# Up projection moved into the next step's first output projection, and softmax inverses sent through device memory

**Profiler page.** How to read it: one execution, slowest core, us unless ns; L and a number is a source line. 1 busy time by engine, 2 the same in 40 slices (tenths; PEclk the granted TensorE clock), 3 DMA queues, 4 the chain that set the end, 5 groups by cost and what they waited for, 6 DMA issues and landing times.

```text
span 3861.8 us, 128502 instructions
## 1 busy us (share of the span) xinstructions
PE 3715.6 (96%) x45209; PEld 2413.1 (62%) x45209; DVE 2210.2 (57%) x7648; ACT 2397.9 (62%) x6846; POOL 1482.7 (38%) x4039
## 2 busy tenths in 40 slices
PE   8999999999999999999999999999999999999997
PEld 6666666666666666666666666666666666566664
DVE  4555565565565565555555655655655655555554
ACT  2666656666566666666666666666666666566664
POOL 3343333343343443433433433434433434334333
PEclk9999999999999999999999999999999999999998
DMA  4111111111111111111111111111111111111110
GB/s 153 43 37 35 35 52 35 35 46 35 42 45 36 35 38 49 35 35 40 40 42 35 46 35 35 52 35 35 43 44 35 41 40 35 42 46 35 35 41 28
DMA packets 103417, 161.76 MB, mean 42 GB/s; under 512 B 14081, under 2 KB 46849, under 8 KB 102738
## 3 DMA queue, kind: packets, MB, share of 16 engines
q1 hardware_dynamic: 102738, 153.05, 12.2%
HBM read 84.31 MB, written 34.64 MB: 31 GB/s over the span
## 4 chain that ended last, share of the span: by engine, by line
PE 91%; ACT 4%; issue 4%; ACTq 0%; POOL 0%; DMA 0%; DVE 0%; POOLq 0%; SPq 0%; DVEq 0%
PE d_bank L920 23%; PE pt_bank L1009 13%; PE d_bank L928 12%; PE s_bank L952 9%; PE d_bank L924 9%; PE pv_bank L1038 9%; PE d_bank L931 4%; PE d_bank L913 3%; PE pv_bank L1041 3%; PE d_bank L938 3%; ACT probs L558 2%; PE pt_bank L1019 1%; PE d_bank L935 1%; ACT ht L536 1%; ACT kw L550 1%
## 5 line engine op out<-in xcount | busy, mean ns | idle before, releaser
L621 ACT ACTIVATE pts<-pt_bank 128x512 f32<-128x512 f32 (+1 forms) x1024 | 594.9, 581 | 1219.0 <-PE pt_bank L1009 1207.5
L920 PE MATMUL d_bank<-ht,wqkv 128*128 128x256 f32 x4160 | 1093.8, 384 | 1.3 <-issue 1.3
L491 POOL TENSOR_SCALAR_AFFINE_SELECT pts<-pts 128x256 f32<-128x256 f32 x896 | 366.2, 409 | 1810.9 <-ACT pts L621 1810.9
L558 ACT ACTIVATE probs<-probs,negm 128x272 f32<-128x272 f32 (+1 forms) x2052 | 1035.4, 507 | 0.7 <-DVE negm L765 0.6
L747 DVE COPY_PREDICATED s_bank<-beyond,s_bank 128x512 f32<-128x512 int8 x448 | 311.9, 696 | 1152.8 <-PE s_bank L952 1152.8
L920 PEld LDWEIGHTS d_bank<-ht,wqkv 128*128 128x128 f32 x4160 | 714.3, 191 | 171.3 <-issue 84.7
L765 DVE CUSTOM_DVE_ANT_0 probs<-s_bank,mask_none 128x272 f32<-128x272 f32 x1664 | 637.3, 437 | 56.9
L1009 PEld LDWEIGHTS pt_bank<-ident,probs 128*128 128x128 f32 x3968 | 470.6, 141 | 315.7 <-issue 206.2
L1009 PE MATMUL pt_bank<-ident,probs 128*128 128x128 f32 x3968 | 619.7, 277 | 26.7 <-issue 17.9
L493 POOL TENSOR_SCALAR_AFFINE_SELECT pts<-pts 128x256 f32<-128x256 f32 x1024 | 438.3, 428 | 276.0 <-ACT pts L621 276.0
L924 PE MATMUL d_bank<-wqkv,ht 128*128 128x512 f32 x1032 | 529.8, 606 | 0.0
(11 more groups left out here) (100 smaller groups left out, 3791.7 us busy)
## 6 DMA issues: line engine op xcount, KB each, us to landing
xin<-in_x SPq DMA_DIRECT2D x66, 512.0 KB, 4.8
x<-in_x SPq DMA_DIRECT2D x66, 512.0 KB, 3.7
out<-x SPq DMA_DIRECT2D x66, 512.0 KB, 2.8
kw<-kw SPq DMA_DIRECT2D x64, 512.0 KB, 4.2
gab<-scr_g SPq DMA_DIRECT2D x8, 512.0 KB, 4.4
wqkv<-in_w_qkv_t SPq DMA_DIRECT2D x1, 3072.0 KB, 20.9
wo<-in_wmod SPq DMA_DIRECT2D x1, 1024.0 KB, 5.4
x<-in_wmod SPq DMA_DIRECT2D x1, 1024.0 KB, 7.6
```

The costliest lines, as they stand in the source:

```text
L491: pool.affine_select(out=pair[:, :, FAR, :], in_=pair[:, :, DIAG, :], compare_op=ALU.is_ge, fill=0.0, base=-1, pattern=[[0, 2], [-1, P]], ...
L558: act.activation(probs[:, h, lo:KEPT], probs[:, h, lo:KEPT], ACT.Exp, scale=-1.0, bias=negm[:, tile, h:h + 1], accum_out=sums[:, tile, h:h ...
L621: act.activation(pts[:, h:h + 2, lo:3, :], pt_bank[:, :].rearrange("p (a b n) -> p a b n", a=2, b=2)[:, :, lo - 1:2, :], ACT.Copy).then_in ...
L920: return pe.matmul(bk[:, gi * CH:(gi + 1) * CH], wqkv[:, k, col:col + P], ht[:, par, k, :], start=k == 0, stop=k == KD - 1)
```

**Old kernel.**

- median of three runs: 3866.16 us (3853.53 to 3867.83)
- profiled execution: 3863.52 us, span 3861.8 us, granted TensorE clock 0.991
- busy TensorE / weight loads / VectorE / ScalarE / GpSimd: 3715.6 (96%) / 2413.1 / 2210.2 / 2397.9 / 1482.7 us
- chain that ended last: PE 91%, ACT 4%, issue 4%
- of it by line: probabilities' transposes (L1009) 13%, inverses' transposes (L1019) 1%
- issue to landing of 512 KB DMAs: out 2.8 us, x 3.7 us, kw 4.2 us, xin 4.8 us

**Task.**

```python
mod = (_silu(L0_c) @ L0_wmod).reshape(L0_c.shape[0], 6, 1, -1)
sa, ca, ga, sb, cb, gb = (mod[:, i] for i in range(6))
ga = (2 * (ga >= 0) - 1) * jnp.maximum(jnp.abs(ga), 0.25)
gb = (2 * (gb >= 0) - 1) * jnp.maximum(jnp.abs(gb), 0.25)
h = _layernorm(x) * (1 + ca) + sa
x = x + ga * attention(h, w_qkv, w_out)     # softmax(scores) @ values, then @ w_out.T
h = _layernorm(x) * (1 + cb) + sb
s = jnp.einsum('btd,dm->btm', h, Win) + bin_
a = jax.nn.relu(s[..., None] * W1 + b1)
g = jnp.einsum('btmh,mh->btm', a, W2) + b2
x = x + gb * (jnp.einsum('btm,md->btd', g, Wout) + bout)
```

**Patch.** The up projection (UP, with the copy of its result and the eight ReLU and accumulate steps behind it) leaves the end of a step and stands between the second and the third atom of the next step's OP0. The other dense products change places and banks accordingly. The two transposes of the repeated inverses are gone: VectorE inverts, turns blocks of 32 x 32, and the sync engine writes eight rows of 128 inverses to device memory (four DMAs), waits for them, and reads them back, repeated over 32 partitions (four DMAs), into `rts`, which `normalize` reads. These DMAs stand in the sync engine's program behind the value rows of the prefix; those of the third and fourth quad stand behind the store of the output rows and the load of the next ones.

```diff
-DENSE = [("OP0", 4, 86), ("QK0", 8, 43), ("QK1", 4, 43), ("G", 1, 53), ("QK1", 4, 43), ("OP1", 2, 86), ("DN0", 1, 86),
-         ("OP1", 2, 86), ("V1", 2, 86), ("DN1", 1, 86), ("V1", 2, 86), ("QK2", 4, 43), ("T1a", 1, 44), ("QK2", 4, 43),
-         ("V2", 2, 86), ("T1b", 1, 44), ("V2", 2, 86), ("QK3", 2, 43), ("T2a", 1, 44), ("QK3", 3, 43), ("T2b", 1, 44),
-         ("QK3", 3, 43), ("UP", 4, 43)]
-
-BANKS = (("OP0", "QK1", "DN0", "V1", "T1a", "V2", "T2a", "T2b"), ("QK0", "G", "OP1", "DN1", "QK2", "T1b", "QK3", "UP"))
+DENSE = [("OP0", 2, 86), ("UP", 4, 43), ("OP0", 2, 86), ("QK0", 8, 43), ("QK1", 8, 43), ("OP1", 2, 86), ("G", 1, 53),
+         ("OP1", 2, 86), ("V1", 2, 86), ("DN0", 1, 86), ("V1", 2, 86), ("QK2", 2, 43), ("DN1", 1, 86), ("QK2", 3, 43),
+         ("T1a", 1, 44), ("QK2", 3, 43), ("V2", 2, 86), ("T1b", 1, 44), ("V2", 2, 86), ("QK3", 2, 43), ("T2a", 1, 44),
+         ("QK3", 3, 43), ("T2b", 1, 44), ("QK3", 3, 43)]
+
+BANKS = (("OP0", "QK1", "G", "V1", "DN1", "T1a", "V2", "T2a", "T2b"), ("UP", "QK0", "OP1", "DN0", "QK2", "T1b", "QK3"))
...
-    return {0: 44, 1: 33 if i % 8 == 1 else 0, 2: 44, 3: 103 + (195 if i % 8 == 3 else 0)}[i % 4]
+    return {0: 44, 1: 11 if i % 8 == 1 else 0, 2: 44, 3: 103 + (195 if i % 8 == 3 else 0)}[i % 4]
...
-RELU_AT = [0, 1, 1, 2, 3, 4, 5, 5]
-ACC_AT = [1, 2, 2, 4, 4, 5, 6, 6]
-SUMS = ("OP0", "DN0", "OP1", "DN1")
+RELU_AT = [3, 3, 4, 5, 5, 6, 7, 8]
+ACC_AT = [4, 4, 5, 6, 6, 8, 8, 9]
+SUMS = ("OP0", "OP1", "DN0", "DN1")
...
+            def spread_inverse(s, q):
+
+                turned, written = sp.to_reg(s.n(QUADS, q + 1 + CREDIT_RR)), sp.to_reg(s.n(64 * QUADS, 64 * q + 64))
+                sp.wait_ge(rr_ready, turned)
+                for b in range(4):
+                    sp.dma_start(scr_r[q % 2, :, b * DH:(b + 1) * DH], rinvt[b * DH:b * DH + 8, q % 2, :]).then_inc(rr_out, 16)
+                sp.wait_ge(rr_out, written)
+                for j in range(4):
+                    row = scr_r[q % 2, :, :].rearrange("(g j) t -> j g t", j=4)[j:j + 1, :, :]
+                    sp.dma_start(rts[j * DH:(j + 1) * DH, q % 2, :, :], row.to_broadcast([DH, 2, P])).then_inc(rts_in[q % 2], 16)
...
+                spread_inverse(s, 0)
+                spread_inverse(s, 1)
                 sp.wait_ge(add_done, summed)
                 sp.dma_start(out_rows[bass.ds(rows_out, CH), :].rearrange("(t p) d -> p t d", p=P),
                              x2[:, s.k, :, :]).then_inc(stored[s.k], 16)
                 sp.wait_ge(stored[s.k], left)
                 sp.dma_start(x2[:, s.k, :, :], x_rows[bass.ds(rows0, CH), :].rearrange("(t p) d -> p t d", p=P)).then_inc(res_loaded[s.k], 16)
+                spread_inverse(s, 2)
+
+                spread_inverse(s, 3)
...
-                act.wait_ge(o_ready, s.n(QUADS, m + CREDIT_O))
-                act.activation(tails[:, :], pt_bank[:, 0:3 * P], ACT.Copy).then_inc(pt_free, 1)
+                act.wait_ge(pv_ready, s.n(QUADS, m + CREDIT_PV))
+                act.activation(tails[:, :], pt_bank[:, 0:P], ACT.Copy).then_inc(pt_free, 1)
...
-                dve.wait_ge(pt_ready, s.turn("P", q) + 1)
-                dve.reciprocal(rinv[:, :], sums[:, tile, h:h + 8]).then_inc(rr_ready, 1)
-                dve.wait_ge(rr_ready, s.n(2 * QUADS, 2 * q + 1 + CREDIT_RR))
-                dve.tensor_copy(rrep[:, :, :], rinv[:, :].unsqueeze(2).to_broadcast([P, 8, DH])).then_inc(rr_ready, 1)
+                dve.reciprocal(rinv[:, q % 2, 0:8], sums[:, tile, h:h + 8]).then_inc(inverted, 1)
+                wait_apart(dve, (inverted, s.n(QUADS, q + 1)))
+                dve.transpose(rinvt[:, q % 2, :], rinv[:, q % 2, :]).then_inc(rr_ready, 1)
 
             def normalize(s, m):
 
                 tile, half = (1, 1) if m == 0 else divmod(m - 1, 2)
+                dve.wait_ge(rts_in[(m + 1) % 2], s.n(64 * (QUADS // 2), 64 * ((m + 1) // 2)) + CREDIT_IN * ((m + 1) % 2))
                 dve.wait_ge(pv_ready, s.n(QUADS, m + 1 + CREDIT_PV))
                 dve.tensor_tensor(ot[:, tile, 2 * half:2 * half + 2, :].rearrange("p g n -> p (g n)"),
-                                  pv_bank[:, half * 2 * P:(half + 1) * 2 * P], tails[:, P:3 * P], ALU.mult).then_inc(o_ready, 1)
+                                  pv_bank[:, half * 2 * P:(half + 1) * 2 * P],
+                                  rts[:, (m + 1) % 2, :, :].rearrange("p g n -> p (g n)"), ALU.mult).then_inc(o_ready, 1)
...
-                pe.wait_ge(rr_ready, s.n(2 * QUADS, 2 * m + CREDIT_RR))
                 pe.wait_ge(pack_done, s.n(QUADS, m + CREDIT_PACK))
                 pe.wait_ge(pt_free, s.turn("P", m) + CREDIT_T)
-                pe.transpose(pt_bank[:, 0:P], ppack[:, :, :].rearrange("p h k -> p (h k)"), ident[:, :])
-                for g in range(2):
-                    ins = pe.transpose(pt_bank[:, (1 + g) * P:(2 + g) * P],
-                                       rrep[:, 4 * g:4 * g + 4, :].rearrange("p h d -> p (h d)"), ident[:, :])
+                ins = pe.transpose(pt_bank[:, 0:P], ppack[:, :, :].rearrange("p h k -> p (h k)"), ident[:, :])
                 ins.then_inc(pt_ready, 1)
...
-                        pe.wait_ge(*s.taken("T2b"))
+                        pe.wait_ge(*s.taken("T2b", 1))
...
-        EPI = ["OP0", "G", "OP1", "DN0", "DN1", "T2a", "T2b", "UP", "G_", "DN0_", "DN1_"]
+        EPI = ["UP", "OP0", "G", "OP1", "DN0", "DN1", "T2a", "T2b", "UP_", "G_", "DN0_", "DN1_"]
```

More of the change, by code:

```diff
@@ L24 @@
 GROUPS, QUADS, PAIRS = SLOTS // 4, SLOTS // 8, SLOTS // 2
-DENSE = [("OP0", 4, 86), ("QK0", 8, 43), ("QK1", 4, 43), ("G", 1, 53), ("QK1", 4, 43), ("OP1", 2, 86), ("DN0", 1, 86),
-         ("OP1", 2, 86), ("V1", 2, 86), ("DN1", 1, 86), ("V1", 2, 86), ("QK2", 4, 43), ("T1a", 1, 44), ("QK2", 4, 43),
-         ("V2", 2, 86), ("T1b", 1, 44), ("V2", 2, 86), ("QK3", 2, 43), ("T2a", 1, 44), ("QK3", 3, 43), ("T2b", 1, 44),
-         ("QK3", 3, 43), ("UP", 4, 43)]
-BANKS = (("OP0", "QK1", "DN0", "V1", "T1a", "V2", "T2a", "T2b"), ("QK0", "G", "OP1", "DN1", "QK2", "T1b", "QK3", "UP"))
-ORDER = [name for items in zip(*BANKS) for name in items]
+DENSE = [("OP0", 2, 86), ("UP", 4, 43), ("OP0", 2, 86), ("QK0", 8, 43), ("QK1", 8, 43), ("OP1", 2, 86), ("G", 1, 53),
[3 rows of a table added]
+BANKS = (("OP0", "QK1", "G", "V1", "DN1", "T1a", "V2", "T2a", "T2b"), ("UP", "QK0", "OP1", "DN0", "QK2", "T1b", "QK3"))
+ORDER = [name for items in BANKS for name in items]
 ATOMS = {name: sum(n for other, n, _ in DENSE if other == name) for name in ORDER}
-PER_BANK = len(BANKS[0])
+PER_BANK = tuple(len(items) for items in BANKS)
 PRO = (5, 4)
 def attention_weight(i):
-    return {0: 44, 1: 33 if i % 8 == 1 else 0, 2: 44, 3: 103 + (195 if i % 8 == 3 else 0)}[i % 4]
+    return {0: 44, 1: 11 if i % 8 == 1 else 0, 2: 44, 3: 103 + (195 if i % 8 == 3 else 0)}[i % 4]
 def share_out():
@@ L100 @@
 PER_TURN = len(TURNS)
-CREDIT_T, CREDIT_O, CREDIT_RR, CREDIT_PV, CREDIT_SEL, CREDIT_PACK, CREDIT_ADD, CREDIT_G = 1, 1, 1, 1, 1, 1, 2, 16
+CREDIT_T, CREDIT_O, CREDIT_RR, CREDIT_PV, CREDIT_SEL, CREDIT_PACK, CREDIT_ADD, CREDIT_G, CREDIT_IN = 1, 1, 1, 1, 1, 1, 2, 16, 16
 LN_DVE, LN_POOL = 8, 12
@@ L174, in attention_block @@
         pts = sb("pts", [P, HEADS, 3, P])
-        tails = sb("tails", [P, 3 * P])
+        tails = sb("tails", [P, P])
         negm = sb("negm", [P, 2, HEADS])
         sums = sb("sums", [P, 2, HEADS])
-        rinv = sb("rinv", [P, 8])
-        rrep = sb("rrep", [P, 8, DH])
+        rinv = sb("rinv", [P, 2, DH])
+        rinvt = sb("rinvt", [P, 2, DH])
+        rts = sb("rts", [P, 2, 2, P])
         ot = sb("ot", [P, 2, G, P])
@@ L185, in attention_block @@
         cs = sb("cs", [P, 4, KD * NB])
+        scr_r = nc.dram_tensor("scr_r", (2, 8, P), F32)
         scr_g = nc.dram_tensor("scr_g", (NB, 2, D), F32)
@@ L210, in attention_block @@
         pack_done, rr_ready, pv_ready, o_ready = sem("pack_done"), sem("rr_ready"), sem("pv_ready"), sem("o_ready")
+        inverted, rr_out = sem("inverted"), sem("rr_out")
+        rts_in = [sem(f"rts_in{i}") for i in range(2)]
         add_done, relu_ready, acc_done = sem("add_done"), sem("relu_ready"), sem("acc_done")
@@ L240, in item @@
                 bk = 0 if name in BANKS[0] else 1
-                return bk, self.n(PER_BANK, PRO[bk] + BANKS[bk].index(name) - PER_BANK * back)
+                return bk, self.n(PER_BANK[bk], PRO[bk] + BANKS[bk].index(name) - PER_BANK[bk] * back)
             def ready(self, name, back=0):
@@ L305, in attention_block @@
         gate_rows = [tmp[0:NB, i, :] for i in range(2)]
-        SETUP_SILU, SETUP_MOD, SETUP_GATES, SETUP_DVE = 4, 6, 16, 22
+        SETUP_SILU, SETUP_MOD, SETUP_GATES, SETUP_DVE = 4, 6, 16, 23
         SETUP_PE = 6
@@ L310, in attention_block @@
         ZEROED = CONST + 2
-        EPI = ["OP0", "G", "OP1", "DN0", "DN1", "T2a", "T2b", "UP", "G_", "DN0_", "DN1_"]
+        EPI = ["UP", "OP0", "G", "OP1", "DN0", "DN1", "T2a", "T2b", "UP_", "G_", "DN0_", "DN1_"]
         def epi_item(name):
             i = EPI.index(name)
```

(33 more changed lines are left out.)

**Predicted.** TensorE was taken to bound the kernel, busy 96% of the span. From 3866 us, 80 for the wait and 88 for the transposes came off and 4 for the epilogue was added: 3702 us, range 3665 to 3770.

**Effect.** Faster: a run takes 3.1% less time than it did.

The kernel after takes 3740.14 us (median of four runs, 3739.82 to 3744.01) against 3862.6 us before (four runs too): ratio 0.9688, 95% interval 0.9666 to 0.9709, 122.5 us less. The forecast was 3702 us.

A forecast was written before the change was run, and what follows sets the result against it.

The forecast's parts named there:

- The wait ahead of UP: TensorE's wait before UP for ScalarE's copy of QK3, once in each of 64 steps: 75 to 84 us off.
- The transposes: The 512 transposes of the inverses leave TensorE's stream at 0.154 to 0.189 us each: 79 to 97 us off.
- The late third quad: The third quad's inverses, behind the store and load, may come 2 us late; VectorE's next score work is three slots on.
- The rival in which it holds OP0 for 3 us in each step: Third round after slot 32 holds OP0: 64 x 3 = 192 us, ending at about 3890 us; slower had chance 0.05.
- The epilogue's 2 to 5 us more: The epilogue gets UP in front, adding some 2 to 5 us; 4 us in the sum.
- the 9 us allowed for: One round of inverses through device memory takes under 9 us, against 10.5 us from inversion to use.

**Why the prediction was right in its direction and range, and 38 us too low.**

**The main cause.** TensorE was the bound, and the change took 122.5 us off, 3862.6 to 3740.1 us, chiefly because TensorE no longer waits, once in each of the 64 steps, for ScalarE to take QK3 out of the bank that UP needs. With the new place of UP and the new dense order alone, and the inverses still transposed on TensorE, the kernel took 3761.0 us: 101 us of the gain. With the inverses sent through device memory alone it took 3821.7 us: 40 us. Together they give less than the sum of 141 us, because the kernel with both has short waits that neither has alone. The forecast had the two parts at 80 and 88 us; that one was too small and the other too large brought its sum nearer to the result, which is luck.

**The wait ahead of UP was sized too small: 75 to 84 us were forecast, 101 us measured.** The forecast took the total of the waiting list, 84.0 us, and took some off. But an idle time in that list begins at the modelled end of the last matmul, later than the next one could have begun. What the stream loses is read from start to start. TensorE's timeline of the kernel before:

```profile
2053.81 0.60 PE L920 MATMUL d_bank<-ht,wqkv 128*128 128x256 f32 x2
2055.72 1.13 PE L931 MATMUL d_bank<-h2t,win 128*128 128x256 f32 x4 [1.31 <-ACT kw L550]
```

Where nothing waits, the next product begins 0.43 us after the start of two matmuls of 256 columns. Here it begins 1.91 us after it: 1.48 us lost, not 1.31, and 64 times that is 95 us. The median step became 1.80 us shorter, 115 us over the run; the 0.32 us beyond the wait were not traced, and some 14 us of the 115 were lost again at the turns of the loop over the batches.

**The transposes were sized too large: 79 to 97 us were forecast; 40 us came alone, and 21 us on top of the moved UP.** This was the step that failed. The forecast divided the busy time of their group by their count, 0.154 to 0.189 us each. TensorE's timeline before shows what one takes from the stream:

```profile
2002.33 0.27 PE L1017 MATMUL pt_bank<-ident,ppack 128*128 128x128 f32 x1
2002.44 0.38 PE L1019 MATMUL pt_bank<-ident,rrep 128*128 128x128 f32 x2
2002.66 0.59 PE L928 MATMUL d_bank<-wo,ot 128*128 128x512 f32 x1
```

From 2002.44 to 2002.66 two transposes pass: 0.110 us each, 56 us for all 512. The busy time also counts the end of the group's last one, while the next product is already running: the two are drawn until 2002.82, and the next starts at 2002.66. The Trainium skill, Perfetto Trace Analysis, section "Summary: the profiler window per engine type", says that TensorE's reported end is an estimate; the trace agrees in that the two are drawn as 0.38 us and cost 0.22. The runs bear the smaller price out: without the transposes the median step became 58.73 - 57.87 = 0.86 us shorter, 55 us over 64 steps, of which 15 us were lost again at the turns; and two idle transposes a quad put into the new kernel made it 29 us longer, not 79 to 97.

**What the sum left out: the gain was partly given back in new short waits, 141 us for the parts against 122.5 us together.** The forecast added both terms and asked only whether the DMAs would be late. In the median step the inverses alone gave 0.86 us, the moved UP alone 1.80 us and both together 2.25 us: 0.41 us less than the sum, 26 us over 64 steps. The timelines show where.

Half of it, 0.21 us, is a wait of T2b for ScalarE, which has to take T2a out of their bank first: the weight loads wait 23.4 us for it in the kernel after, and not at all with UP alone. TensorE's timeline at T2b (the x4 of `ident,xn`), first with UP alone, then in the kernel after:

```profile
2003.99 0.60 PE L924 MATMUL d_bank<-ht,wqkv 128*128 128x256 f32 x2
2004.43 0.60 PE L917 MATMUL d_bank<-ident,xn 128*128 128x128 f32 x4
2004.86 0.60 PE L924 MATMUL d_bank<-ht,wqkv 128*128 128x256 f32 x2
```

```profile
2043.47 0.60 PE L950 MATMUL d_bank<-ht,wqkv 128*128 128x256 f32 x2
2044.06 0.66 PE L943 MATMUL d_bank<-ident,xn 128*128 128x128 f32 x4
2044.55 0.60 PE L950 MATMUL d_bank<-ht,wqkv 128*128 128x256 f32 x2
```

From start to start 0.44 and 0.43 us became 0.59 and 0.49 us. A faster TensorE is not the reason, as the wait is as long with two idle transposes a quad put back. It came with a third edit, which neither part had when run alone: the weight of a quad's transposes in the sharing out of atoms over slots, 33 before and 11 after, moves QK3's first atom from a place shortly ahead of T2a to one two slots earlier. ScalarE takes 2.5 us in both kernels from its copy of that slot's probabilities to the end of its job for T2a, but TensorE now comes to T2b one atom, 0.43 us, sooner. No run puts this weight back by itself. With T2a one atom earlier the time stayed the same (3717.0 against 3717.3 us), as ScalarE's job stayed behind the same exponentials.

Another 0.12 us is DN0's bank, which QK2 needs after two more atoms of V1, while VectorE first does its statistics: this wait costs 0.05 us a step with UP alone and 0.16 us in the kernel after, where TensorE gets there sooner. With nothing changed but VectorE taking DN0 before its statistics the kernel took 3717.3 us, 23 us less, and the median step fell from 56.48 to 56.32 us; that is 10 us in the steps, and the other 13 us lie beside the turns of the loop. The last 0.1 us a step lies right at DN0, where no wait is listed, and stays open.

**The late third quad was forecast rightly.** It was to come some 2 us late and do no harm. VectorE waited 183.3 us for it, 2.9 us a step, and TensorE did not: with these DMAs ahead of the store that wait vanished, the median step stayed at 56.48 us, and the kernel took 3734.6 us, 5.5 us less and not clear of noise. The rival in which it holds OP0 for 3 us in each step did not occur.

**The epilogue's 2 to 5 us more did not show.** A batch is 15.2 us shorter in the trace (468.5 to 453.3 us from turn to turn), and eight such batches make 122 of the 123.5 us between the two spans.

**A smaller part stays open: the turns of the loop.** At each of the seven turns TensorE waits about 2.4 to 4.7 us for issue, 17.9 us in all before, 22.5 us after, 25.7 us with the inverses alone, 26.8 us with UP alone, 18.2 us with the idle transposes, 20.2 us with DN0 taken sooner. Around them it then runs at granted clock 0.50, for 24, 38, 38, 34, 17 and 24 us in the same order. If half of that is lost (an estimate), waits and clock together cost some 15 us more with the inverses alone than before, and 14 us more with UP alone: just what the two totals lack against 64 times the median step. Why the waits for issue differ is not shown, and two kernels a few us apart may differ in this alone.

**What to carry to other kernels.**

Price a matmul that leaves or joins TensorE's stream, and a wait in it, from start to start in the timeline: busy time per count overstates a short matmul in a stream (0.154 to 0.189 us against 0.110 here), and the list of waits understates a gap (1.31 against 1.48 us). When two savings on the bounding engine are added, look for the bank whose taker is just in time now; a faster stream, or an atom moved to another slot, will find it late. Moving one job in such a taker's program was worth 23 us here. A transfer that is late for an engine with slack need not cost anything: here the list of waits showed 183 us for it, and taking them away changed the time by no more than the noise.

**What the runs showed of the hardware that was not expected.**

At a turn of the loop TensorE stands idle and then runs at half clock. Busy time by stretch of the kernel after (PEclk is the granted clock as a share of full speed, the third number from the end), around the turn at 1878 us:

```profile
1874.00:1877.00 3.00, 0.65 (x4) 0.23 (x2) 0.97 (x5) 0.92 (x4) 0.00 (x0) 1.00 0.08 15
...
1878.00:1881.00 3.00, 2.94 (x5) 1.50 (x6) 0.55 (x4) 1.17 (x5) 0.41 (x1) 0.50 0.20 46
1881.00:1884.00 3.00, 3.00 (x8) 1.92 (x7) 0.00 (x0) 0.28 (x1) 0.00 (x0) 0.51 0.01 3
1884.00:1887.00 3.00, 3.00 (x65) 1.87 (x67) 0.87 (x2) 2.15 (x7) 0.41 (x1) 1.00 0.02 5
```

After 3.41 us of idle time the clock is 0.50, the lower level of 1.2 GHz, until about 1884 us, and then full again. Before the change it looked so, around its turn at 1944 us, after 2.48 us of idle time:

```profile
1944.30:1948.00 3.70, 3.68 (x6) 1.47 (x7) 0.90 (x5) 1.67 (x6) 0.41 (x1) 0.56 0.02 7
1948.00:1949.00 1.00, 1.00 (x6) 0.59 (x4) 0.00 (x0) 0.35 (x1) 0.00 (x0) 0.91 0.00 0
```

The Trainium skill, TensorE: Matmul & The Clock Gate, Part 1, says that the clock falls to half when the engine was idle; the trace agrees at these two turns, 0.50. The slow stretch lasted over 3 us there and almost 7 us in the first example. There was one, short or long, at all seven turns of the kernel after and at six of the seven before. At the other one the clock stayed full behind a pause of 2.50 us:

```profile
2878.00:2886.00 8.00, 5.50 (x21) 2.91 (x21) 3.24 (x14) 3.91 (x13) 0.79 (x2) 1.00 0.03 8
```

The step of that turn took 57.95 us, those of the other six 59.2 to 60.8 us. So behind a pause of about 3 us the slow clock costs some 1 to 3 us more, as half of the slow stretch also gives (an estimate).

A round of the inverses through device memory was quicker than the 9 us allowed for: in the first round shown of the kernel after, writes and reads are issued within 4.5 us (2059.00 to 2063.52), and a read lands 1.9 us after its issue (median). From the first issue to the last landing a round takes 5.8 us (median of all 256), and 7.6 us for the third quad.
